# A recommendation tower on one core: the vectors of a tile stored field by field, read by the Gram matmuls at a stride

## The chip, the cores and the metric

The kernel runs on one core of a Trainium2 chip. The metric is the device time of one execution in microseconds (us). Every core has five engines with queues of their own: TensorE (PE in the profile, its weight loads PEld), VectorE (DVE), ScalarE (ACT), GpSimd (POOL) and SyncE (SP), which here only issues transfers. TensorE reads SBUF and writes PSUM.

## The reference

512 samples, each with one dense vector and 26 embedding vectors, all of 128 numbers. The 27 vectors of a sample are multiplied with one another, and the 351 products above the diagonal go through a small network with the dense vector:

```python
e = jnp.stack([tbl_0[ids[:, 0]], ..., tbl_25[ids[:, 25]]], axis=1)         # 512 x 26 x 128
combined = jnp.concatenate([dense_features[:, None, :], e], axis=1)         # 512 x 27 x 128
interactions = jnp.einsum('bnd,bmd->bnm', combined, combined)               # 512 x 27 x 27
z = jnp.concatenate([dense_features, interactions[:, _TRIU_I, _TRIU_J]], axis=1)
h = jnp.concatenate([z, dense_features], axis=1)
h = jnp.maximum(h @ W_top1 + b_top1, 0.0)
h = jnp.maximum(h @ W_top2 + b_top2, 0.0)
y = h @ W_top3
```

## The kernel before

The samples are cut into four tiles of 128. All arithmetic is float32 or its reduced form (fp32r) on TensorE. `vecs` holds, with the 128 dimensions of a vector along the partitions, all 27 vectors of all samples. It is filled in two ways, and read in one.

**Looked-up fields.** For nine small tables (`found`) the whole table is loaded (SP, L225), split into two fp32r parts (`high` by ACT at L369, `low` by DVE at L312), and multiplied on TensorE with one-hot rows (`pick`, L481). The one-hot rows are made by DVE (L316) and, the last chunk of each table, by ACT (L404 and L408) from the ids that TensorE has spread over the partitions (`wanted`). The result, one field of up to four tiles, lies in PSUM (`top`, also called `picked`), and ACT copies it into `vecs` (`place_picked`, shown as L369 vecs<-top). Table m+2 is requested once `low` of table m is made.

**Gathered fields.** GpSimd gathers the rows of the 17 other fields by indirect DMAs, tile after tile (L268); the dense features count as field 0. `GROUPS` puts the 18 into eight groups of one to four. TensorE transposes a group into one of two PSUM banks (`turned`, L499), and a copy places it in `vecs` (`place`): for tile 0 by ACT, for the later tiles even groups by DVE (L280) and odd ones by ACT (L369 vecs<-turned). TensorE can't transpose the next group of the same bank until the copy is done.

**The Gram matmuls.** For each sample of a tile, `grams(t, h)` multiplies the sample's 27 vectors with themselves, for half h of the samples, 64 of them in one call (L515). Four samples in a row go to four quadrants of 32 PSUM partitions. The profile shows each such float32 matmul as two weight loads and two matmuls, 1024 of each in all.

**After the Gram matmuls.** For each half, ACT copies the products out of PSUM into `pair_dots` in 16 small copies (`lay_under`, L369 pair_dots<-gram), and DVE lays others over them in 16 predicated copies (`lay_over`, L340), quadrant by quadrant behind ACT. Then TensorE multiplies with the first layer's weights (`dense_products` L523, `pair_products` L532), with the transposes of the next tile set in between; the second and third layer (L548, L556) of a tile run beside the Gram work of the next. The order of each engine's work is written out by hand: on TensorE per tile grams(t, 0), the second layer's first half of tile t-1, grams(t, 1), its second half, for tile 0 the ninth `pick`, then dense products, transposes, third layer, pair products.

Of the kernel before, what the change touches and what calls it, by code (L numbers as in the profile page):

```python
# [1 line left out]

# [10 lines left out]
P = 128  # L38
# [4 lines left out]
N = FIELDS + 1  # L43
# [22 lines left out]
def groups_before(t, n, b=None):  # L66

    each = [len(GROUPS)] + [len(GROUPS) - 1] * (t - 1) if t else []
    return sum(len([i for i in range(many) if b is None or i % 2 == b]) for many in each + [n])


def quadrant_slots(g):

    return min(RUN, SLOTS - RUN * g)
# [16 lines left out]
def dlrm(nc, dense, ids, tables, w1, pair_weights, over_rows, b1, w2, b2, w3, out):  # L91
    batch = dense.shape[0]
    tiles = batch // P
# [7 lines left out]
    first_tile = [0] * len(FOUND) + [1]  # L101
    width = [batch - P * t for t in first_tile]
# [3 lines left out]
    with ctx:  # L106
        def sb(name, shape, dt=F32):
            return ctx.enter_context(nc.sbuf_tensor(name, shape, dt))
# [4 lines left out]
        def sem(name):  # L113
            return ctx.enter_context(nc.semaphore(name))
# [2 lines left out]
        ids16 = sb("ids16", [P, tiles, len(found)], F16)  # L117
        dense_sb = sb("dense_sb", [P, tiles, P])
        rows = sb("rows", [P, tiles, len(GATHERED), P])
        vecs = sb("vecs", [P, tiles, P, N])  # L120
        dense_t = sb("dense_t", [P, tiles, P])
        pair_dots = sb("pair_dots", [P, RUN, P])
        h1 = sb("h1", [P, u1, P])
# [29 lines left out]
        sent_ids, picked = acc, top  # L153
# [26 lines left out]
        picked_placed = sem("picked_placed")  # L180
        transposed = sem("transposed")
        placed = [sem(f"placed_from_bank{b}") for b in range(2)]
# [15 lines left out]
        def parts(m):  # L198

            columns = CHUNKS[m] * P  # L200
            return [slice(0, columns // 2), slice(columns // 2, columns)] if m == 0 else [slice(0, columns)]
# [5 lines left out]
        def vector_chunks_before(m):  # L207

            return sum(n - 1 for n in CHUNKS[:m])

        def chunk_rows(m, c):

            return onehot[:, m % 2, c * width[m]:(c + 1) * width[m]]
# [59 lines left out]
        def place(eng, copy, t, n):  # L273

            first, many = GROUPS[n]
            eng.wait_ge(transposed, groups_before(t, n) + 1)
            src = turned[n % 2][:, 0:many * P].rearrange("d (n p) -> d n p", n=many)
            if first == 0:
                copy(dense_t[:, t, :], src[:, 0, :])
            copy(vecs[:, t, :, first:first + many].rearrange("d p n -> d n p"), src).then_inc(placed[n % 2], 1)  # L280

        def gram_cells(h, q, first, many):

            return gram[h][Q * q:Q * q + Q, 0:HALF * N].rearrange("k (p c) -> k c p", c=N)[:, first:first + many, :]

        def dot_cells(h, q, g, first, many):

            return pair_dots[Q * g:Q * g + Q, first:first + many, Q * q + HALF * h:Q * q + HALF * h + HALF]

        @block.vector  # L290
        def _(dve):
# [32 lines left out]
            def place_mine(t, groups):  # L324
                for n in groups:
                    if n % 2 == 0:
                        place(dve, dve.tensor_copy, t, n)
# [38 lines left out]
        @block.scalar  # L366
        def _(act):
            def copy(dst, src):
                return act.activation(dst, src, ACT.Copy)  # L369

            def place_picked(m):
                act.wait_ge(rows_picked, m + 1)
                v = found[m] + 1
                copy(vecs[:, first_tile[m]:, :, v].rearrange("d t p -> d (t p)"),
                     picked[m % 2][:, 0:width[m]]).then_inc(picked_placed, 1)
                for n in AFTER_PICK.get(m, []):
                    place(act, copy, 0, n)

            def split(m, n):

                if n < len(parts(m)) - 1:
                    act.wait_ge(first_half_loaded, 16)
                else:
                    act.wait_ge(table_loaded[m % 2], m // 2 * 16 + 16)
                if m >= 2:

                    act.wait_ge(rows_picked, m - 1)
                columns = parts(m)[n]
                copy(high[:, m % 2, columns], table[:, m % 2, columns]).then_inc(high_made, 1)

            for m in range(len(found)):
                split(m, 0)
                act.wait_ge(ids_sent, m + 1)
                if m >= 2:

                    act.wait_ge(onehot_made, vector_chunks_before(m - 1))
                copy(wanted[:, m % 2, 0:width[m]], sent_ids[m % 2][:, 0:width[m]]).then_inc(wanted_made, 1)
                for n in range(1, len(parts(m))):
                    split(m, n)

                act.wait_ge(minus_row_made, 2)
                act.wait_ge(wanted_made, m + 1)
                last_chunk = CHUNKS[m] - 1
                act.activation(distance[:, 0:width[m]], wanted[0:height, m % 2, 0:width[m]], ACT.Abs,  # L404
                               bias=minus_row[0:height, int(m >= len(FOUND)), last_chunk:last_chunk + 1]
                               ).then_inc(distance_made, 1)
                act.wait_ge(distance_made, m + 1)
                act.activation(chunk_rows(m, last_chunk), distance[:, 0:width[m]], ACT.Relu, scale=-1.0,  # L408
                               bias=one[0:height, :]).then_inc(last_chunk_made, 1)
                if m >= 1:  # L410
                    place_picked(m - 1)
            act.wait_ge(weights_loaded, WEIGHTS * 16)

            def place_mine(t, groups):
                for n in groups:
                    if n % 2 == 1:
                        place(act, copy, t, n)

            place_mine(1, AFTER_PICKS)
            def lay_under(t):  # L420

                for h in range(2):

                    act.wait_ge(gram_done, t * 2 + h + 1)
                    for q in range(NQ):
                        for g in range(NQ):
                            w = quadrant_slots(g)
                            last = copy(dot_cells(h, q, g, 0, w), gram_cells(h, q, FOLD + RUN * g, w))
                        last.then_inc(laid_under, 1)

            def second_layer(t):

                for v in range(u2):
                    act.wait_ge(layer2_done, t * u2 + v + 1)
                    act.activation(h2[:, v, :], top[v][:, 0:P], ACT.Relu, bias=b2_sb[:, v:v + 1]).then_inc(relu2, 1)  # L435

            for t in range(tiles):
                lay_under(t)
                if t == 0:
                    place_picked(len(FOUND))  # L440
                if t:
                    second_layer(t - 1)
                if t + 1 < tiles:
                    place_mine(t + 1, AFTER_DENSE[t] + sum(AFTER_BLOCK[t][:half], []))

                act.wait_ge(layer1_done, t * 2 + 1)
                for u in range(half):
                    last = act.activation(h1[:, u, :], acc[0][:, u * P:(u + 1) * P], ACT.Relu,
                                          bias=b1_sb[:, u:u + 1])
                last.then_inc(relu1[0], 1)  # L450
                if t + 1 < tiles:
                    place_mine(t + 1, sum(AFTER_BLOCK[t][half:], []))
            second_layer(tiles - 1)

        @block.tensor
        def _(pe):
# [45 lines left out]
            def grams(t, h):  # L502

                if h == 0:

                    pe.wait_ge(picked_placed, len(FOUND) + int(t >= first_tile[-1]))
                    for b in range(2):
                        pe.wait_ge(placed[b], groups_before(t + 1, 0, b))
                    if t:

                        pe.wait_ge(laid_over_all, t * 2)
                for m in range(HALF):
                    for q in range(NQ):
                        p = Q * q + HALF * h + m
                        last = pe.matmul(gram[h][Q * q:Q * q + N, m * N:(m + 1) * N],  # L515
                                         vecs[:, t, p, :], vecs[:, t, p, :], start=True, stop=True)
                last.then_inc(gram_done, 1)

            def dense_products(t):
# [111 lines left out]
```

## Time and profile before

| what | value |
|---|---|
| median of 3 runs | 127.21 us |
| lowest and highest | 125.4 and 127.36 us |
| span of the profiled execution | 123.9 us |
| granted TensorE clock, mean | 0.986 |

The span runs from the first to the last instruction of one execution; the time of a run holds what lies around it as well. The profiled execution has no time of its own listed beside its span, so its distance to the runs is that of the span: 3.3 us under the median. Engines work side by side, so busy times don't add up to the span. A row with "x32" merges consecutive instructions of one kind, and its second number is the time from the first one's start to the last one's end.

### The profile page before, as it was taken

How to read it: one execution, taken by the hardware profiler on the slowest of the kernel's cores; microseconds unless marked ns; L12 is line 12 of the kernel's file. 1: busy time of each engine (PE TensorE's matmuls, PEld its weight loads, DVE VectorE, ACT ScalarE, POOL GpSimd, SP SyncE). 2: the span in 40 equal slices, each digit the busy share in tenths (PEclk: the TensorE clock that was granted, in tenths of full speed). 3: DMA queues.
4: the chain of work that ended last, by engine and by line, in shares of the span. 5: the costliest groups of instructions: out<-in, count | busy, mean ns of one | idle time of the engine just before them, and what ended most of it. 6: DMA issues, size and time to landing. Idle time of an engine off the chain costs nothing.

```text
span 123.9 us, 3839 instructions
## 1 busy us (share of the span) xinstructions
PE 96.5 (78%) x1551; PEld 81.5 (66%) x1551; DVE 80.5 (65%) x246; ACT 80.7 (65%) x209; POOL 74.3 (60%) x77
## 2 busy tenths in 40 slices
PE   4939887969794984694859999869997489746993
PEld 4837566848683663573759888758887469635890
DVE  5075395766939782909999743998529984499311
ACT  4072769999999755749599534994339955399111
POOL 3887887887788887878878787878787300000000
PEclk9999999999999999769999999999999999999999
DMA  1665554646443566772212121222121100000000
GB/s 40 172 169 181 195 189 163 214 161 206 157 167 127 149 210 157 198 197 61 68 49 64 42 67 49 64 48 64 45 66 49 46 0 5 5 5 0 0 0 1
DMA packets 6423, 11.92 MB, mean 96 GB/s; under 512 B 2643, under 2 KB 3155, under 8 KB 6406
## 3 DMA queue, kind: packets, MB, share of 16 engines
q1 hardware_dynamic: 4198, 7.16, 17.6%
q0 software_dynamic: 2208, 4.53, 14.4%
q8 instruction: 12, 0.20, 0.7%
q14 instruction: 5, 0.04, 0.1%
HBM read 11.68 MB, written 0.00 MB: 94 GB/s over the span
## 4 chain that ended last, share of the span: by engine, by line
DMA 27%; DVE 23%; ACT 23%; PE 20%; issue 5%; SPq 0%; DVEq 0%; ACTq 0%
DMA table<-in_tbl_dram 27%; ACT pair_dots L369 11%; DVE pair_dots L340 11%; PE acc L532 10%; ACT high L369 4%; ACT vecs L369 4%; PE gram L515 4%; DVE onehot L316 4%; DVE vecs L280 4%; DVE low L312 4%; PE turned L499 3%; PE top L548 2%; PE top L556 1%; ACT distance L404 1%; ACT h L435 1%
## 5 line engine op out<-in xcount | busy, mean ns | idle before, releaser
L268 POOL DMA_INDIRECT rows<-in_tbl_dram,ids_sb x69 | 73.4, 1064 | 22.0 <-issue 20.7
L481 PE MATMUL top<-onehot,high 125*128 125x512 f32 (+1 forms) x74 | 31.7, 428 | 10.9 <-DVE onehot L316 10.9
L369 ACT ACTIVATE pair_dots<-gram 32x64 f32<-32x64 f32 (+1 forms) x128 | 26.6, 208 | 12.0 <-PE gram L515 10.2
L340 DVE COPY_PREDICATED pair_dots<-over,gram 32x64 f32<-32x64 int32 (+2 forms) x128 | 27.0, 211 | 7.8 <-ACT pair_dots L369 6.0
L481 PE MATMUL top<-onehot,low 125*128 125x512 f32 (+1 forms) x74 | 30.8, 416 | 0.0
L316 DVE TENSOR_SCALAR onehot<-wanted,row 125x512 fp32r<-125x512 f16 (+1 forms) x65 | 26.1, 472 | 0.0
L481 PEld LDWEIGHTS top<-onehot,high 125*128 125x128 f32 x74 | 15.4, 209 | 15.5 <-issue 8.6
L312 DVE TENSOR_TENSOR low<-table,high 125x1024 fp32r<-125x1024 f32 (+2 forms) x10 | 11.5, 1151 | 20.2 <-ACT high L369 18.2
L369 ACT ACTIVATE high<-table 125x1024 fp32r<-125x1024 f32 (+2 forms) x10 | 10.0, 1004 | 15.0 <-DMA table<-in_tbl_dram 15.0
L515 PE MATMUL gram<-vecs 128*27 128x27 f32 x1024 | 12.9, 193 | 7.4 <-issue 6.0
L515 PEld LDWEIGHTS gram<-vecs 128*27 128x27 f32 x1024 | 10.9, 104 | 9.7 <-issue 8.8
L481 PEld LDWEIGHTS top<-onehot,low 125*128 125x128 f32 x74 | 15.5, 210 | 2.5
L369 ACT ACTIVATE vecs<-turned 128x256 f32<-128x256 f32 (+3 forms) x17 | 12.9, 819 | 6.3 <-PE turned L499 6.2
L532 PE MATMUL acc<-pair_dots,w_pair 128*128 128x128 f32 (+1 forms) x128 | 16.7, 278 | 0.3 <-DVE pair_dots L340 0.3
L532 PEld LDWEIGHTS acc<-pair_dots,w_pair 128*128 128x128 f32 (+1 forms) x128 | 15.3, 192 | 1.2 <-DVE pair_dots L340 1.2
L280 DVE COPY vecs<-turned 128x512 f32<-128x512 f32 (+2 forms) x12 | 10.2, 852 | 4.1 <-PE turned L499 4.1
L499 PE MATMUL turned<-ident,rows 128*128 128x128 f32 x69 | 10.5, 276 | 0.3
L369 ACT ACTIVATE vecs<-top 128x512 f32<-128x512 f32 (+1 forms) x9 | 10.6, 1175 | 0.0
L548 PE MATMUL top<-h,w_sb 128*128 128x128 f32 x64 | 9.0, 286 | 0.2 <-issue 0.2
L499 PEld LDWEIGHTS turned<-ident,rows 128*128 128x128 f32 x69 | 8.1, 141 | 1.3 <-DVE vecs L280 0.7
L548 PEld LDWEIGHTS top<-h,w_sb 128*128 128x128 f32 x64 | 7.7, 191 | 0.6 <-issue 0.4
L404 ACT ACTIVATE distance<-wanted,minus_row 125x512 f32<-125x512 f16 (+1 forms) x9 | 6.4, 708 | 0.7
(34 smaller groups left out, 54.1 us busy)
## 6 DMA issues: line engine op xcount, KB each, us to landing
table<-in_tbl_dram SPq DMA_DIRECT2D x7, 500.0 KB
rows<-in_tbl_dram,ids_sb POOLq DMA_INDIRECT x69, 5.1
w_pair<-pair_weights SPq DMA_DIRECT2D x4, 256.0 KB, 8.3
table<-in_tbl_dram SPq DMA_DIRECT2D x1, 625.0 KB
w_sb<-in_W_top_dram SPq DMA_DIRECT2D x1, 512.0 KB, 7.8
table<-in_tbl_dram SPq DMA_DIRECT2D x2, 250.0 KB
dense_sb<-in_r_dense_features_dram SPq DMA_DIRECT2D x1, 256.0 KB, 11.6
w_dense<-in_W_top_dram SPq DMA_DIRECT2D x1, 256.0 KB, 4.1
```

What stands on the lines that cost most here:

```text
L268: pool.indirect_dma_start(out=rows[:, t, n, :], out_offset=None, in_=tables[f], in_offset=bass.IndirectOffsetOnAxis(ap=ids_sb[:, t, f:f + ...
L280: copy(vecs[:, t, :, first:first + many].rearrange("d p n -> d n p"), src).then_inc(placed[n % 2], 1)
L312: dve.tensor_tensor(low[:, m % 2, columns], table[:, m % 2, columns], high[:, m % 2, columns], ALU.subtract).then_inc(low_made, 1)
L316: dve.tensor_scalar(chunk_rows(m, c), wanted[0:height, m % 2, 0:width[m]], row[0:height, int(m >= len(FOUND)), c:c + 1], None, ALU.is_equa ...
L340: last = dve.copy_predicated(dot_cells(h, q, g, j, w - j), rows_over.to_broadcast([Q, w - j, HALF]), gram_cells(h, q, RUN * g + j - 1, w - j))
L369: return act.activation(dst, src, ACT.Copy)
L404: act.activation(distance[:, 0:width[m]], wanted[0:height, m % 2, 0:width[m]], ACT.Abs, bias=minus_row[0:height, int(m >= len(FOUND)), las ...
L481: last = pe.matmul(picked[m % 2][:, 0:width[m]], part[:, m % 2, c * P:(c + 1) * P], chunk_rows(m, c), start=(c == 0 and part is high), sto ...
L499: last = pe.transpose(turned[n % 2][:, (v - first) * P:(v - first + 1) * P], src, ident[:, :])
L515: last = pe.matmul(gram[h][Q * q:Q * q + N, m * N:(m + 1) * N], vecs[:, t, p, :], vecs[:, t, p, :], start=True, stop=True)
L532: last = pe.matmul(acc[u // half][:, u % half * P:(u % half + 1) * P], w_pair[0:k, j, u * P:(u + 1) * P], pair_dots[0:k, j, :], start=Fals ...
L548: last = pe.matmul(top[v][:, 0:P], w2_sb[:, u, v * P:(v + 1) * P], h1[:, u, :], start=(u == 0), stop=(u == u1 - 1))
```

## The change

`vecs` was [128 partitions, tile, sample, 27 fields]: the 27 numbers of a sample on a partition lay next to each other, and a field's samples 27 elements (108 bytes) apart. It becomes [128 partitions, tile, 27 fields, sample]: a field's 128 samples lie next to each other, and a sample's 27 fields 128 elements (512 bytes) apart. The copies into `vecs` write runs of 128 adjacent elements in place of single elements at a stride; both operands of the Gram matmuls are read at a stride of 512 bytes in place of 108 adjacent bytes. No instruction is added, taken away or moved on any engine, and no wait changes.

```diff
-        vecs = sb("vecs", [P, tiles, P, N])
+        vecs = sb("vecs", [P, tiles, N, P])
...
             if first == 0:
                 copy(dense_t[:, t, :], src[:, 0, :])
-            copy(vecs[:, t, :, first:first + many].rearrange("d p n -> d n p"), src).then_inc(placed[n % 2], 1)
+            copy(vecs[:, t, first:first + many, :], src).then_inc(placed[n % 2], 1)
...
                 v = found[m] + 1
-                copy(vecs[:, first_tile[m]:, :, v].rearrange("d t p -> d (t p)"),
-                     picked[m % 2][:, 0:width[m]]).then_inc(picked_placed, 1)
+                copy(vecs[:, first_tile[m]:, v, :],
+                     picked[m % 2][:, 0:width[m]].rearrange("d (t p) -> d t p", p=P)).then_inc(picked_placed, 1)
...
                         last = pe.matmul(gram[h][Q * q:Q * q + N, m * N:(m + 1) * N],
-                                         vecs[:, t, p, :], vecs[:, t, p, :], start=True, stop=True)
+                                         vecs[:, t, :, p], vecs[:, t, :, p], start=True, stop=True)
```

## Rows read from the trace of the kernel before

**Rows 1.** The page: busy times, and the chain that ended last by engine.

```profile
PE 96.5 (78%) x1551; PEld 81.5 (66%) x1551; DVE 80.5 (65%) x246; ACT 80.7 (65%) x209; POOL 74.3 (60%) x77
...
DMA 27%; DVE 23%; ACT 23%; PE 20%; issue 5%; SPq 0%; DVEq 0%; ACTq 0%
```

**Rows 2.** Timeline of ACT, table phase: start us, us, instructions, [idle before, releaser].

```profile
18.76 1.06 ACT L369 ACTIVATE high<-table 125x1024 fp32r<-125x1024 f32 x1 [1.32 <-DMA table<-in_tbl_dram]
...
24.62 1.08 ACT L369 ACTIVATE high<-table 125x1024 fp32r<-125x1024 f32 x1
...
40.98 1.06 ACT L369 ACTIVATE high<-table 125x1024 fp32r<-125x1024 f32 x1 [0.57 <-DMA table<-in_tbl_dram]
...
54.48 1.27 ACT L369 ACTIVATE high<-table 125x1280 fp32r<-125x1280 f32 x1 [2.62 <-DMA table<-in_tbl_dram]
```

**Rows 3.** Timeline of DVE, from the last table to tile 0.

```profile
57.26 3.06 DVE L316 TENSOR_SCALAR onehot<-wanted,row 125x384 fp32r<-125x384 f16 x9
...
60.84 1.17 DVE L280 COPY vecs<-turned 128x512 f32<-128x512 f32 x1
```

**Rows 4.** Timeline of all engines, tile 0 to tile 1.

```profile
60.71 7.12 ACT L369 ACTIVATE pair_dots<-gram 32x64 f32<-32x64 f32 x32 [1.37 <-PE gram L515]
61.83 7.25 DVE L340 COPY_PREDICATED pair_dots<-over,gram 32x48 f32<-32x48 int32 x32
63.83 0.42 PE L481 MATMUL top<-onehot,high 125*128 125x384 f32 x1
67.20 0.34 PE L481 MATMUL top<-onehot,low 125*128 125x384 f32 x1
69.13 1.16 PE L532 MATMUL acc<-pair_dots,w_pair 128*128 128x128 f32 x8 [0.26 <-DVE pair_dots L340]
```

**Rows 5.** Groups by form: the Gram matmuls and their loads.

```profile
L515 PE MATMUL gram<-vecs 128*27 128x27 f32 x1024 | 12.9, 193 | 7.4 <-issue 6.0 <-DVE vecs L280 0.5
L515 PEld LDWEIGHTS gram<-vecs 128*27 128x27 f32 x1024 | 10.9, 104 | 9.7 <-issue 8.8
```

**Rows 6.** Timeline: the Gram bursts of tiles 0 to 3, and who follows.

```profile
58.65 3.39 PE L515 MATMUL gram<-vecs 128*27 128x27 f32 x219 [1.80 <-issue]
74.03 1.81 PE L515 MATMUL gram<-vecs 128*27 128x27 f32 x128
75.89 6.20 ACT L369 ACTIVATE pair_dots<-gram 32x64 f32<-32x64 f32 x28 [3.40 <-PE gram L515]
89.70 1.81 PE L515 MATMUL gram<-vecs 128*27 128x27 f32 x128
91.86 7.10 ACT L369 ACTIVATE pair_dots<-gram 32x64 f32<-32x64 f32 x32 [3.28 <-PE gram L515]
105.92 2.12 PE L515 MATMUL gram<-vecs 128*27 128x27 f32 x229 [0.55 <-DVE vecs L280]
107.23 7.10 ACT L369 ACTIVATE pair_dots<-gram 32x64 f32<-32x64 f32 x32 [2.15 <-PE gram L515]
```

**Rows 7.** Groups by form: copies that write `vecs` at a stride.

```profile
L369 ACT ACTIVATE vecs<-top 128x512 f32<-128x512 f32 x8 | 9.6, 1204 | 0.0
L280 DVE COPY vecs<-turned 128x512 f32<-128x512 f32 x6 | 7.0, 1170 | 2.4 <-PE turned L499 2.3
L280 DVE COPY vecs<-turned 128x128 f32<-128x128 f32 x3 | 1.2, 412 | 1.8 <-PE turned L499 1.8
```

**Rows 8.** Groups by form: the nearest copies that write adjacent elements.

```profile
L369 ACT ACTIVATE dense_t<-turned 128x128 f32<-128x128 f32 x1 | 0.3, 348 | 0.0
L369 ACT ACTIVATE high<-table 125x512 fp32r<-125x512 f32 x2 | 1.3, 630 | 4.9 <-DMA table<-in_tbl_dram 4.9
L279 DVE COPY dense_t<-turned 128x128 f32<-128x128 f32 x3 | 0.9, 292 | 0.6 <-PE turned L499 0.6
```

**Rows 9.** Timeline, tile 2 to 3: a transpose that waits for a copy; an unbroken run of matmuls.

```profile
85.23 0.14 PEld L499 LDWEIGHTS turned<-ident,dense_sb 128*128 128x128 f32 x1 [0.24 <-DVE vecs L280]
115.37 3.84 PE L532 MATMUL acc<-pair_dots,w_pair 128*128 128x128 f32 x32
```

## The prediction

> **What bounds the kernel now.** I read the page first, for busy shares and the chain [rows 1]. No engine is busy more than 78% of the span, and the chain that ended last passes through DMA, DVE, ACT and PE in turn. So no total decides: the kernel has to be cut into stages, each with its own last wait.
>
> The table phase runs to 58.65 us, where the first Gram matmul starts. In ACT's timeline the second and the sixth table are waited for, and the last lands at 54.48 us [rows 2]. Between those two waits ACT starts table 3 with no idle time, 5.86 us after table 2, while four tables take (40.98 - 18.76) / 4 = 5.56 us each. The loads set the pace, with ACT level with them in the middle. Then DVE is the last in line: one-hot rows to 60.3 us, a weight sum, and a copy into `vecs` of 1.17 us, right behind which its laying-over begins at 61.83 us [rows 3, 4].
>
> In the tile phase a tile is a fixed relay: first half of the Gram matmuls, 7.1 us of small copies on ACT with DVE about 1 us behind, then pair products and the next tile's transposes on PE [rows 4, 6]. The first Gram half lies bare on the path, since ACT waits for it: from the first matmul to ACT's start it is 2.06, 1.86, 2.16 and 1.31 us in tiles 0 to 3 [rows 6]. The second half hides behind ACT's first sixteen copies, 7.10 / 2 = 3.55 us.
>
> **Part 1: the copies become shorter.** DVE writing `vecs` takes 412 ns for 128 elements and 1170 ns for 512, so 758 / 384 = 1.97 ns an element at the stride [rows 7]. Adjacent elements cost ACT (630 - 348) / 384 = 0.73 ns each [rows 8]; for its copies of 512 elements I take 610 ns (under 630, which is a copy out of SBUF) where 1204 ns stand now, 0.59 us less. DVE's copy of 128 adjacent elements takes 292 ns, 0.12 us less than the strided one [rows 7, 8]; for 512 I put 292 + 384 x 1.04 = 690 ns, 0.48 us less (1.04 ns is DVE's cost if it handles one element per cycle, an estimate between ACT's 0.73 and the strided 1.97; with either the saving is 0.60 or 0.12 us).
>
> What of it is on the path:
> - Table phase: ACT saves about 0.6 us for each looked-up field and 0.5 us for each group of up to two, up to 1.5 us a table. But the loads wait for nothing that ACT gives except the request for the table after next. Bounds: nothing, if the loads are bound by themselves, or 1.5 us, if one table's whole saving brings the later requests forward and the loads follow. I take 0.5, near the lower end, as ACT waits for the data at tables 2, 6 and 8.
> - Tile 0: DVE's last copy before laying over, 0.48 us. The first Gram matmul also starts 0.58 us earlier, at 58.05 us, since ACT's copy of the eighth field is before it.
> - Between tiles: in tile 2 to 3 and its like, PE can't transpose into a bank before DVE's copy of 1.17 us is over, and the pair products already queued don't fill the time (the weight load at 85.23 us was released by that copy [rows 9]). I count 0.3 us for tile 1 and 0.5 us each for tiles 2 and 3, for the wait and the last copy before the Gram matmuls.
>
> Sum of part 1: 0.5 + 0.48 + 0.3 + 0.5 + 0.5 = 2.3 us.
>
> **Part 2: the Gram matmuls read at a stride.** No row shows TensorE reading SBUF at a stride, so its price is bounded by others. First, what a pair of records costs now. Tile 3's first half is 128 of each kind and is through in 1.31 us, less the 0.19 us that one takes [rows 5, 6]: 1.12 / 128 = 8.75 ns. An unbroken run of pair products has 32 in 3.84 us, with 128 columns: (3.84 - 0.28) / 32 = 111 ns, or 0.87 ns a column [rows 9]. At that rate 27 columns take 23.4 ns. Since the Gram record takes 8.75, about three of the four quadrants work side by side, and with all four the array would need 5.9 ns. So there is slack of 2.9 ns a record before a slower read shows.
>
> The lower bound is no penalty. The next is half speed in each quadrant: 2 x 5.9 = 11.7 ns. The upper bounds come from rows 7: a lone element at a stride costs SBUF 1.97 ns when DVE writes it. If TensorE's read has that price, the 0.87 ns a column (I read it as two passes of 0.43 ns) become 2 x 1.97, and a record takes 27 x 3.94 / 4 = 27 ns with four quadrants side by side, 106 ns with none. If an element is fetched once for both passes, it is 13 ns and 53 ns.
>
> I take 27 ns: the strided writes are the only lone accesses in SBUF that the trace has, and that the quadrants work side by side is measured here. A first half then takes G = 128 x 27 / 1000 + 0.19 = 3.65 us. What this adds:
> - Tile 0: 58.05 + 3.65 = 61.7 us for ACT's start, 1 us late, but DVE came late anyway. PE decides: the second half ends at 65.2 us, the ninth table's `pick` takes 67.54 - 63.83 = 3.7 us, dense products and four transposes 1.35 us, together 70.25 us where 69.13 us stands now [rows 4]. +1.1 us, which contains the 0.48 us saved above, so +1.6 beside part 1.
> - Tile 1: +1.8 us for the first half. The second half with eight records of the second layer between (0.9 us) ends 8.0 us after the start; ACT wants it at 3.65 + 3.55 = 7.2 us. +0.8 us more.
> - Tile 2: 3.65 - 2.16 = +1.5, and again +0.8 us.
> - Tile 3: 3.65 - 1.31 = +2.3 us; nothing stands between the halves there, so no more.
>
> Sum of part 2: 1.6 + 2.6 + 2.3 + 2.3 = 8.8 us. Net: 8.8 - 2.3 = +6.5 us. On the profiled execution that is 123.9 + 6.5 = 130.4 us of span; on the median 127.21 + 6.5 = 133.7 us.
>
> The trace shows three quadrants' worth of work at once, as said. [...]
>
> **Rivals.**
> A. The read at a stride is cheap. At half speed a record takes 11.7 ns, at 13 ns with one fetch for both passes: G is 1.7 to 1.9 us. Tiles 1 and 2 are at that already (they have pauses that the profile calls issue [rows 5]), tile 3 pays 0.4 to 0.6 us, so the net is -1.8 us: 125.4 us. With no penalty at all it is -2.3 us or a little better: 124.7 us. This is the side on which it is faster; it holds if the record stays under about 17 ns. For it: the slack of 2.9 ns a record, and pauses that would absorb more. Against it: both ACT and DVE lose half their rate or more at a stride. [...]
>
> B. The quadrants no longer work side by side, because lone elements of four streams get in one another's way in SBUF. Each nanosecond a record above 27 costs 128 x 2 halves x 4 tiles = 1.02 us, as both halves are bare by then. At 53 ns: 6.5 + 26.6 = +33 us, 160 us. At 106 ns: +87 us, 215 us. For it: four streams with 27 lone elements each ask for far more accesses than now. Against it: the trace has no sign of four readers disturbing one another.
>
> C. The copies don't get shorter (the time is that of PSUM, not of the stride). Then part 1 is 0 and the time is 136 us with my price, 129 us with rival A's 13 ns. Rows 8 speak against it.
>
> **How the numbers follow.** A measurement of this kernel can tell a change of about 2%, 2.5 us. My forecast (records of 20 to 35 ns, 129 to 142 us) gets 0.37. Rival A gets 0.32, 0.12 of it for no penalty or nearly none, which is just at 2% faster. Rival B gets 0.28, half of it beyond 161 us. C gets 0.03. The likeliest single value is 133.7 us. The range has to reach to rival A on one side and to the milder form of B on the other: 124.5 to 161 us. Faster by over 2%: 0.1; within 2%: 0.24; slower: 0.66.
>
> **What would show it.** In the profile after: the copies of 512 elements near 0.6 (ACT) and 0.7 us (DVE); a Gram burst of 128 records of 3.5 us and ACT's wait for it about 1.5 to 2.3 us longer; in tiles 1 and 2 a second wait of ACT between its sixteenth and seventeenth copy; the last table still waited for, at 54 us. I am wrong if bursts stay under 2 us (rival A) or go over 5 us (rival B).

## The result, and the profile after

| kernel | median us | lowest to highest | span of the profiled execution |
|---|---|---|---|
| before | 127.28 | 125.4 to 128.41 | 123.9 |
| changed | 137.19 | 136.78 to 138.22 | 135.4 |

The changed kernel takes 1.087 times as long, with an interval of 1.080 to 1.093. The forecast was 133.7 us, 1.05 times. The kernel before was run once more here than in the table ahead of the prediction. Some executions of a kernel are a few per cent slower than its others, mostly at a lower granted TensorE clock (the kernel before, beside pad4, from 125.42 us at 0.972 to 131.88 us at 0.934); the medians and ranges hold all of them, every ratio with its interval only the fast ones.

The groups by form show both parts of the change (line, engine, operation, shapes, count, busy us and mean ns, idle before):

```profile
L490 PE MATMUL gram<-vecs 128*27 128x27 f32 x1024 | 26.0, 291 | 2.6 <-issue 2.6
L490 PEld LDWEIGHTS gram<-vecs 128*27 128x27 f32 x1024 | 25.4, 211 | 3.5 <-issue 3.0
...
L344 ACT ACTIVATE vecs<-top 128x512 f32<-128x512 f32 x8 | 4.6, 578 | 0.0
...
L255 DVE COPY vecs<-turned 128x512 f32<-128x512 f32 x6 | 4.1, 688 | 3.0 <-PE turned L474 2.9
...
L255 DVE COPY vecs<-turned 128x128 f32<-128x128 f32 x3 | 0.9, 292 | 2.5 <-PE turned L474 2.5
```

The copies fell from 1204 to 578 ns and from 1170 to 688 ns [rows 7]. The Gram matmuls keep PE busy for 26.0 us where it was 12.9 us, and their pauses for "issue" fell from 6.0 to 2.6 us, of which 2.17 us stand ahead of tile 0's burst [rows 5]. The bursts and who waits for them, from the timeline of TensorE and then of ACT:

```profile
59.78 6.34 PE L490 MATMUL gram<-vecs 128*27 128x27 f32 x256 [2.17 <-issue]
...
75.60 1.16 PE L507 MATMUL acc<-pair_dots,w_pair 128*128 128x128 f32 x8 [1.09 <-DVE pair_dots L315]
...
80.14 3.32 PE L490 MATMUL gram<-vecs 128*27 128x27 f32 x128
...
115.24 6.35 PE L490 MATMUL gram<-vecs 128*27 128x27 f32 x256 [0.43 <-issue]
```

```profile
56.19 1.27 ACT L344 ACTIVATE high<-table 125x1280 fp32r<-125x1280 f32 x1 [3.98 <-DMA table<-in_tbl_dram]
...
59.60 4.08 ACT L344 ACTIVATE vecs<-turned 128x384 f32<-128x384 f32 x1
...
83.55 3.55 ACT L344 ACTIVATE pair_dots<-gram 32x64 f32<-32x64 f32 x16 [4.57 <-PE gram L490]
87.91 3.55 ACT L344 ACTIVATE pair_dots<-gram 32x64 f32<-32x64 f32 x16 [0.81 <-PE gram L490]
...
118.67 7.12 ACT L344 ACTIVATE pair_dots<-gram 32x64 f32<-32x64 f32 x32 [4.44 <-PE gram L490]
```

A first half now takes 83.55 - 80.14 = 3.41 us to ACT's start in tile 1 and 3.43 us in tile 3, where it was 1.86 and 1.31 us [rows 6]. ACT also waits 0.81 us between its sixteenth and seventeenth copy in tile 1, and not at all there in tile 3. This much was foreseen.

What was not foreseen stands in tile 0. ACT's copy of 384 elements at 59.60 us takes 4.08 us, and elsewhere 0.49 us. In the timelines of DVE and of GpSimd, at the same time:

```profile
59.00 8.22 DVE L291 TENSOR_SCALAR onehot<-wanted,row 125x384 fp32r<-125x384 f16 x9
67.15 0.67 DVE L296 TENSOR_TENSOR w_dense<-w_dense,w_again 128x512 f32<-128x512 f32 x1
67.75 0.67 DVE L255 COPY vecs<-turned 128x512 f32<-128x512 f32 x1
68.36 7.19 DVE L315 COPY_PREDICATED pair_dots<-over,gram 32x48 f32<-32x48 int32 x32
```

```profile
58.81 1.10 POOL L243 DMA_INDIRECT rows<-in_tbl_dram,ids_sb  x1 [0.30 <-issue]
60.21 8.43 POOL L243 DMA_INDIRECT rows<-in_tbl_dram,ids_sb  x1 [0.30 <-issue]
```

DVE's nine one-hots take 8.22 us where 3.06 us stood [rows 3], and GpSimd's instruction 8.43 us and not 0.95. Of these, the one-hots and GpSimd's instruction were not changed at all, and ACT's copy should only have become shorter. All three lie beside the Gram burst of 59.78 to 66.12 us. GpSimd is a case of its own: beside the bursts of tiles 1 and 2 its instructions take at most 1.58 us, which one takes in the kernel before too. Each of its instructions of over 2.5 us stands beside a slow DVE instruction, in this run and in the others with slow reads, so the runs don't tell whether it waits for TensorE's reads or behind DVE.

Where the 11.5 us of span went, in three stretches: the last table is there at 56.19 us, 1.7 us later than before [rows 2]; from it to tile 0's first pair products 75.60 - 56.19 = 19.41 us, before 69.13 - 54.48 = 14.65 [rows 2, 4], so 4.8 us more; from there to the end 59.8 and 54.8 us, 5.0 us more. The 4.8 us are DVE's: its one-hots take 5.2 us more and its copy ahead of the laying-over about 0.4 less. TensorE's clock was low there too (granted 0.57 from 68 to 72 us), and the ninth `pick` took 73.03 - 67.88 = 5.15 us where it was 67.38 - 63.83 = 3.55; but TensorE still waited 1.09 us for DVE behind it, so that cost nothing on top.

### The profile page after: what moved, and what is told of

Its sections match the earlier page's. It is cut to its first block, busy times and chain, and to the rows that moved or that the text cites. A ratio compares the mean times of both kernels' runs of the same rounds, so it can differ in the third digit from the quotient of the medians.

```text
span 135.4 us, 3839 instructions
## 1 busy us (share of the span) xinstructions
PE 108.8 (80%) x1551; PEld 96.3 (71%) x1551; DVE 86.7 (64%) x246; ACT 73.8 (54%) x209; POOL 81.2 (60%) x77
## 4 chain that ended last, share of the span: by engine, by line
DMA 33%; PE 31%; DVE 16%; ACT 15%; issue 4%; SPq 0%; DVEq 0%
DMA table<-in_tbl_dram 33%; PE gram L490 12%; PE acc L507 11%; ACT pair_dots L344 10%; DVE onehot L291 6%; DVE pair_dots L315 5%; DVE low L287 4%; ACT high L344 4%; PE top L523 3%; PE turned L474 2%; PE top L531 2%; ACT h L410 1%; DVE vecs L255 0%; DVE w_dense L296 0%; SPq L202 0%
## 5 line engine op out<-in xcount | busy, mean ns | idle before, releaser
L243 POOL DMA_INDIRECT rows<-in_tbl_dram,ids_sb x69 | 80.3, 1163 | 21.8 <-issue 20.7
L315 DVE COPY_PREDICATED pair_dots<-over,gram 32x64 f32<-32x64 int32 (+2 forms) x128 | 27.7, 217 | 9.3 <-ACT pair_dots L344 7.6
L291 DVE TENSOR_SCALAR onehot<-wanted,row 125x512 fp32r<-125x512 f16 (+1 forms) x65 | 31.2, 591 | 0.0
L490 PE MATMUL gram<-vecs 128*27 128x27 f32 x1024 | 26.0, 291 | 2.6 <-issue 2.6
L490 PEld LDWEIGHTS gram<-vecs 128*27 128x27 f32 x1024 | 25.4, 211 | 3.5 <-issue 3.0
L287 DVE TENSOR_TENSOR low<-table,high 125x1024 fp32r<-125x1024 f32 (+2 forms) x10 | 11.5, 1146 | 22.3 <-ACT high L344 22.3
L507 PE MATMUL acc<-pair_dots,w_pair 128*128 128x128 f32 (+1 forms) x128 | 16.6, 278 | 1.1 <-DVE pair_dots L315 1.1
L344 ACT ACTIVATE vecs<-turned 128x256 f32<-128x256 f32 (+3 forms) x17 | 10.3, 632 | 8.7 <-PE turned L474 8.7
L336 DVE TENSOR_SCALAR h<-acc,b_sb 128x128 f32<-128x128 f32 x8 | 6.6, 1086 | 5.6 <-PE acc L507 5.5
L255 DVE COPY vecs<-turned 128x512 f32<-128x512 f32 (+2 forms) x12 | 6.2, 521 | 5.4 <-PE turned L474 5.4
```

The costliest lines, as they stand in the source:

```text
L243: pool.indirect_dma_start(out=rows[:, t, n, :], out_offset=None, in_=tables[f], in_offset=bass.IndirectOffsetOnAxis(ap=ids_sb[:, t, f:f + ...
L287: dve.tensor_tensor(low[:, m % 2, columns], table[:, m % 2, columns], high[:, m % 2, columns], ALU.subtract).then_inc(low_made, 1)
L291: dve.tensor_scalar(chunk_rows(m, c), wanted[0:height, m % 2, 0:width[m]], row[0:height, int(m >= len(FOUND)), c:c + 1], None, ALU.is_equa ...
L315: last = dve.copy_predicated(dot_cells(h, q, g, j, w - j), rows_over.to_broadcast([Q, w - j, HALF]), gram_cells(h, q, RUN * g + j - 1, w - j))
L336: last = dve.tensor_scalar(h1[:, u, :], acc[1][:, (u - half) * P:(u - half + 1) * P], b1_sb[:, u:u + 1], 0.0, ALU.add, ALU.max)
L507: last = pe.matmul(acc[u // half][:, u % half * P:(u % half + 1) * P], w_pair[0:k, j, u * P:(u + 1) * P], pair_dots[0:k, j, :], start=Fals ...
```

## The experiments

The spacing of two Gram records is worked out throughout as in the prediction, from tile 3: (time from the burst's start to ACT's first copy - 0.19 us) / 128. For the changed kernel that is (3.43 - 0.19) / 128 = 25.3 ns. (Two expectations put 24 ns for it.) The last column is the median of the kernel before on the same chip; the chips differ by up to 1.3 us there, so a kernel is best compared with the one beside it.

| run | stride of a sample's elements | record ns | nine one-hots us | median us | before, beside it |
|---|---|---|---|---|---|
| before | 4 bytes | 8.75 | 3.06 | | |
| block2 | 8 bytes | 8.8 | 3.1 | 126.22 | 126.99 |
| block4 | 16 bytes | 14.6 | 3.1 | 127.37 | 126.99 |
| block16 | 64 bytes | 17.7 | 3.1 | 129.47 | 126.99 |
| block32 | 128 bytes | 25.2 | 6.45 | 136.52 | 128.29 |
| block64 | 256 bytes | 24.8 | 8.24 | 137.15 | 128.29 |
| changed | 512 bytes | 25.3 | 8.22 | 137.19 | 127.28 |
| pad4 | 528 bytes | 14.6 | 3.06 | 127.08 | 126.99 |

**The two parts apart.** In copies_only the writes are the new ones, and the matmuls read adjacent elements; in reads_only the writes are the old ones, and the matmuls read at 512 bytes. Both read wrong elements, as many as before.

```diff
 copies_only, against the changed kernel (both operands)
-                                         vecs[:, t, :, p], vecs[:, t, :, p], start=True, stop=True)
+                                         vecs[:, t, :, :].rearrange("d n p -> d (n p)")[:, p * N:(p + 1) * N],
+                                         vecs[:, t, :, :].rearrange("d n p -> d (n p)")[:, p * N:(p + 1) * N], start=True, stop=True)
 reads_only, against the kernel before (both operands)
-                                         vecs[:, t, p, :], vecs[:, t, p, :], start=True, stop=True)
+                                         vecs[:, t, :, :].rearrange("d p n -> d (p n)").rearrange("d (n p) -> d n p", p=P)[:, :, p],
+                                         vecs[:, t, :, :].rearrange("d p n -> d (p n)").rearrange("d (n p) -> d n p", p=P)[:, :, p], start=True, stop=True)
```

> The copies write field by field as in the changed kernel, but each Gram matmul reads 27 adjacent elements of the tile for both operands (other elements than the right ones, the same number of them). My theory (two parts that add up: shorter copies gain about 2.3 us, the strided reads cost the rest): about 125 us, Gram records about 9 ns apart, the nine one-hot instructions of the last table 3.1 us. Rival (the copies don't matter, since the last table's landing sets the pace and was later in the changed kernel because of them): 127 us or more, and the last table lands at 56 us as in the changed kernel, where it landed at 54.5 before.

Measured: 126.4 us, 0.998 of before with an interval of 0.991 to 1.004, so no gain that can be told from none, where 125 was expected. The last table landed at 53.35 us; the rival's reason, that the shorter copies delay it, falls. The copies are as short as expected (579 and 690 ns). In the profiled execution the gain between tiles was partly taken back by TensorE's clock. In its timeline eight pair products take 1.91 us and not 1.06:

```profile
99.00 1.16 PE L508 MATMUL acc<-pair_dots,w_pair 128*128 128x128 f32 x8
...
100.72 1.91 PE L508 MATMUL acc<-pair_dots,w_pair 128*128 128x128 f32 x8
...
106.12 2.12 PE L490 MATMUL gram<-vecs 128*27 128x27 f32 x229 [0.43 <-issue]
```

The granted clock of that stretch (90 to 106 us) is 0.89 in this run's profile: 0.53 from 100 to 102 us, 0.62 from 102 to 104 us, and 1.00 from 96 to 100 and from 104 to 106 us. It was low a second time from 62 to 66 us (0.57), where the ninth `pick` took 67.72 - 62.62 = 5.10 us, so that the stretch from the last table to the first pair products became 69.05 - 53.35 = 15.70 us, 1.05 more than before. In the kernel before only one place was low, 50 to 56 us (0.72). In part, then, the gain was lost to the clock in this execution. In the runs that the ratio compares, the mean granted clock is 0.959 in the middle, and 0.97 for the kernel before; how much of the time that explains wasn't settled.

> The copies write sample by sample as before, but the Gram matmuls read both operands at a stride of 512 bytes (other elements than the right ones). Theory: the changed kernel's 137.2 us plus the 2.3 us of the lost shorter copies, about 139.5 us; DVE's nine one-hot instructions for the last table take about 8 us and not 3, because TensorE's lone reads keep DVE from SBUF. Rival (DVE's slow one-hots come from the new layout of the writes, or from chance): they take 3 us here, and the time is about 134 us.

Measured: 139.05 us, 1.10 of before. Theory borne out: the one-hots take 7.82 us with the old writes.

```profile
54.48 1.27 ACT L369 ACTIVATE high<-table 125x1280 fp32r<-125x1280 f32 x1 [3.42 <-DMA table<-in_tbl_dram]
...
57.26 7.82 DVE L316 TENSOR_SCALAR onehot<-wanted,row 125x384 fp32r<-125x384 f16 x9
...
58.33 6.46 ACT L369 ACTIVATE vecs<-turned 128x384 f32<-128x384 f32 x1
```

The changed kernel is 1.9 us faster than this one by the medians (137.19 against 139.05), which is what the shorter copies are worth beside slow reads.

**One operand at the stride.** In moving_only the stationary operand reads adjacent elements (the expression of copies_only), in weights_only the moving one.

```diff
 moving_only
-                                         vecs[:, t, :, p], vecs[:, t, :, p], start=True, stop=True)
+                                         vecs[:, t, :, :].rearrange("d n p -> d (n p)")[:, p * N:(p + 1) * N],
+                                         vecs[:, t, :, p], start=True, stop=True)
```

> As the changed kernel, but the stationary operand of the Gram matmuls is read from 27 adjacent elements (other ones than the right ones) and only the moving operand at the stride. Theory A (loads and matmuls run beside each other, each held to about 1.8 ns a lone element and pass): the record spacing stays near 24 ns and the time near 137 us. Theory B (both share one way into SBUF, whose accesses add up): the spacing falls to about 14 ns, DVE's one-hots are hurt half as much, and the time is about 129 us.

> As the changed kernel, but only the stationary operand is read at the stride, the moving one from 27 adjacent elements (other ones than the right ones). Theory A: spacing near 24 ns and 137 us. Theory B: about 14 ns and 129 us. If one of this and the run with only the moving operand at the stride is slow and the other not, the cost is that operand's alone.

Measured: 128.0 and 127.74 us, records 16.4 and 16.6 ns apart, one-hots 3.08 us in both. From moving_only's timelines:

```profile
59.10 3.08 DVE L291 TENSOR_SCALAR onehot<-wanted,row 125x384 fp32r<-125x384 f16 x9
...
106.69 3.83 PE L490 MATMUL gram<-vecs 128*27 128x27 f32 x229 [0.43 <-issue]
...
108.98 7.10 ACT L344 ACTIVATE pair_dots<-gram 32x64 f32<-32x64 f32 x32 [3.29 <-PE gram L490]
```

Theory A falls. B has the times and the spacing nearly right (14 ns expected), but not that half the reads do half the harm: one operand at the stride harms DVE not at all. So either operand alone costs little, and the two together bring the slow records (25.3 ns) and the held-up engines (one-hots 8.22 us).

**The distance.** The question is whether the price goes with the lone element or with the distance to the next. pad4 leaves four unused elements behind each field's 128, the blockB kernels keep B samples adjacent (the copies into `vecs` are changed to match, which is not shown):

```diff
 pad4
-        vecs = sb("vecs", [P, tiles, N, P])
+        vecs = sb("vecs", [P, tiles, N, P + 4])
 block2 (B = 2; block4, 16, 32, 64 alike)
-        vecs = sb("vecs", [P, tiles, N, P])
+        vecs = sb("vecs", [P, tiles, P // 2, N, 2])
...
-                                         vecs[:, t, :, p], vecs[:, t, :, p], start=True, stop=True)
+                                         vecs[:, t, p // 2, :, p % 2], vecs[:, t, p // 2, :, p % 2], start=True, stop=True)
```

> As the changed kernel, but a field's row is padded from 128 to 132 elements, so that the 27 elements of a sample lie 528 bytes apart and not 512. [...]

> Pairs of samples adjacent: the elements of a sample lie 8 bytes apart, the copies into vecs write pairs of adjacent elements at a distance of 216 bytes. [...] What this one tells is the price of the writes: near 0.6 us if a pair is enough for full speed, near 1.2 us if not.

> Four samples adjacent: a sample's elements lie 16 bytes apart and span 432 bytes. [...]

> Sixteen samples adjacent: a sample's elements lie 64 bytes apart and span 1728 bytes. [...]

pad4 decides it: 127.08 us, 1.002 of before (0.996 to 1.009). Sixteen bytes more between two elements take away the whole loss. Its timelines:

```profile
57.00 3.06 DVE L291 TENSOR_SCALAR onehot<-wanted,row 125x384 fp32r<-125x384 f16 x9
...
57.13 0.58 ACT L344 ACTIVATE vecs<-top 128x512 f32<-128x512 f32 x1
...
57.76 0.50 ACT L344 ACTIVATE vecs<-turned 128x384 f32<-128x384 f32 x1
...
104.38 3.40 PE L490 MATMUL gram<-vecs 128*27 128x27 f32 x229 [0.43 <-issue]
...
106.44 7.10 ACT L344 ACTIVATE pair_dots<-gram 32x64 f32<-32x64 f32 x32 [3.07 <-PE gram L490]
```

So the distance of 512 bytes makes the loss, and not the lone element alone. The lone element has a smaller part: at 528 bytes as at 16 a record costs 14.6 ns and not 8.75, and at 8 bytes it costs 8.8. So a read at 16 or 528 bytes from the next has a price of its own, 5.9 ns a record, and the distance of 512 bytes adds 10.7 more.

block2 is the fastest version: far below the changed kernel (126.2 us against 137.2), and against the kernel before 0.989 with an interval of 0.980 to 0.999, a gain of about 1% that is barely clear of none. ACT's copies of 512 take 640 ns in it, DVE's 691.

> 32 samples adjacent: a sample's elements lie 128 bytes apart. [...]

> 64 samples adjacent: a sample's elements lie 256 bytes apart. [...]

Both are as slow as 512 bytes (25.2 and 24.8 ns; 6.45 and 8.24 us for the one-hots). 64 bytes cost 17.7 ns. In the strides tried the price goes with what the stride leaves over 128 bytes: 24.8 to 25.3 ns where it leaves nothing (128, 256 and 512), 17.7 ns at 64, and 14.6 ns both at 16 and at 528, which leaves 16 too. What in SBUF makes it so wasn't shown. In every layout here the four samples that go to the four quadrants in a row also lie a multiple of 128 bytes apart; no run moved these streams apart, so their part in the harm is open. With two timed runs each their own times are less sure than the records in their profiles.

**Does DVE's loss come from the burst beside it?** grams_wait holds tile 0's Gram matmuls until DVE's one-hots are made:

```diff
                     if t:
 
                         pe.wait_ge(laid_over_all, t * 2)
+                    else:
+                        pe.wait_ge(onehot_made, vector_chunks_before(len(found)))
```

> The changed kernel with one wait more: TensorE begins tile 0's Gram matmuls only after DVE has made the nine one-hot chunks of the last table. Theory (the strided reads at 512 bytes keep DVE out of SBUF, which cost tile 0 about 5 us on the path): the nine one-hots take 3.1 us and not 8.2; tile 0's pair products start about 2 us earlier although the Gram matmuls start 2.3 us later, so about 135 us. Rival (DVE was slow for another reason, and the Gram matmuls' start is what counts): one-hots stay near 8 us, or the time rises to 139 us.

Measured: 136.96 us, beside 128.29 for the kernel before on that chip; the four runs fall into two pairs, 135.5 and 135.9 us and 138.0 and 139.3. The one-hots are back at 3.05 us, as the theory said, but most of the gain didn't come: from the last table to tile 0's first pair products it is 74.02 - 55.26 = 18.76 us, 0.65 less than in the changed kernel, where about 2 us were expected. The lower pair is near the expected 135 us, in part because the last table came 0.93 us earlier in the profiled one. The timelines of ACT and TensorE, and then of DVE, which shows why:

```profile
55.26 1.27 ACT L344 ACTIVATE high<-table 125x1280 fp32r<-125x1280 f32 x1 [3.94 <-DMA table<-in_tbl_dram]
...
74.02 1.16 PE L509 MATMUL acc<-pair_dots,w_pair 128*128 128x128 f32 x8 [1.09 <-DVE pair_dots L315]
```

```profile
58.11 3.05 DVE L291 TENSOR_SCALAR onehot<-wanted,row 125x384 fp32r<-125x384 f16 x9
61.08 4.03 DVE L296 TENSOR_TENSOR w_dense<-w_dense,w_again 128x512 f32<-128x512 f32 x1
64.50 2.41 DVE L255 COPY vecs<-turned 128x512 f32<-128x512 f32 x1
66.77 7.20 DVE L315 COPY_PREDICATED pair_dots<-over,gram 32x48 f32<-32x48 int32 x32
```

The weight sum, 0.67 us in the changed kernel, takes 4.03 us, and the copy 2.41 and not 0.69: the wait passed on to what stood next in the queue beside the burst.

**Which accesses are harmed.** In the changed kernel ACT's copies into `pair_dots` run beside the second half's matmuls and are not slowed (3.55 us for sixteen). `pair_dots` lies at the same place within 512 bytes as `vecs`, and half 0's columns lie 64 bytes from those that TensorE then reads (samples 0 to 15 of each 32 belong to half 0, the others to half 1). The kernel called shifted moves `pair_dots` by 64 bytes:

```diff
+        spare0 = sb("spare0", [P, 16])
         pair_dots = sb("pair_dots", [P, RUN, P])
+        spare1 = sb("spare1", [P, P - 16])
```

> The changed kernel with pair_dots moved by 64 bytes in SBUF (an unused strip of 16 elements before it and one of 112 behind it, so all other tensors keep their place within 512 bytes). In the changed kernel ACT's copies into pair_dots for half 0 lie, within each 128 bytes, in the other 64 bytes than those TensorE reads for half 1, and they are not slowed (3.55 us for sixteen). [...] Rival (ACT's short writes are never disturbed, only long ones are): 3.55 us and 137 us.

Measured: 147.93 us, 1.148 of before (1.134 to 1.162), 10.7 us above the changed kernel for 64 bytes, and about as much above block64, which ran beside it. The copies beside the second half slow down: in tile 2 a single one takes up to 0.93 us where 0.22 is the middle one, and all 32 in a row take 9.3 us (7.1 us before). DVE's, behind them, take 9.55 us in tiles 1 and 2. ACT's timeline:

```profile
83.16 9.27 ACT L346 ACTIVATE pair_dots<-gram 32x64 f32<-32x64 f32 x32 [4.61 <-PE gram L492]
...
104.78 9.29 ACT L346 ACTIVATE pair_dots<-gram 32x64 f32<-32x64 f32 x32 [4.29 <-PE gram L492]
...
125.84 9.36 ACT L346 ACTIVATE pair_dots<-gram 32x64 f32<-32x64 f32 x32 [4.45 <-PE gram L492]
```

The rival falls: short writes are harmed too when they fall on those 64 bytes of each 128 from which TensorE then reads (in tile 3 9.36 us for 32 copies, and 7.12 in the changed kernel). The author had expected longer copies there and 1 to 3 us more; direction and place were right, the size was more than three times that. The slower copies make up 5 us of it (from the first to the last of a tile 9.3 us where the changed kernel has 7.9, 7.9 and 7.1). Some of the rest is TensorE's clock (tile 3's 32 pair products take 5.47 us where 3.84 us is usual, at a granted clock of 0.50 from 137 to 139 us); how much wasn't separated.

## Why the prediction was right or wrong

**Part 1, the copies.** 610 and 690 ns were put, 578 and 688 measured. The 690 rest on 1.04 ns an element for DVE. The kernel before shows that figure in DVE's `low`, (1493 - 695) / 768 = 1.04 ns, and the changed kernel's copies have (688 - 292) / 384 = 1.03. From the groups by form of the kernel before:

```profile
L312 DVE TENSOR_TENSOR low<-table,high 125x1280 fp32r<-125x1280 f32 x1 | 1.5, 1493 | 3.0 <-ACT high L369 3.0
L312 DVE TENSOR_TENSOR low<-table,high 125x512 fp32r<-125x512 f32 x2 | 1.4, 695 | 3.4 <-ACT high L369 3.4
```

Between pair products and the next Gram matmuls 1.3 us were expected in all. Before it was 74.03 - 69.13, 89.70 - 84.03 and 105.92 - 100.00 us; after it is 80.14 - 75.60, 97.44 - 92.47 and 115.24 - 109.76: 0.36, 0.70 and 0.44, together 1.5 us. The 0.48 us of tile 0 show in pad4 and block2, where DVE isn't held up: 14.24 us from the last table to the first pair products in both, 0.41 less than before. The 0.5 us in the table phase can't be confirmed: the last table lands between 53.35 and 57.63 us in copies_only, moving_only, weights_only and the changed kernel, which are the same up to there. The changed kernel's 1.7 us in that stretch is that scatter as far as the runs show. The whole 2.3 us didn't appear as time: copies_only has 0.998 of before, and its interval ends at 0.991, which is 1.2 us.

**Part 2, the record.** 27 ns were forecast, 25.3 measured, G of 3.65 us against 3.41 to 3.43. The second wait in tiles 1 and 2 was put at 0.8 us and is 0.81 and 0.78; tile 3 has none, as said. From tile 0's pair products to the end 7.2 - 1.3 = +5.9 us were forecast and +5.0 measured. But the reason given was wrong. The price was taken from lone writes, as the price of any lone element. A lone read costs 14.6 ns a record (pad4, block4), near the 13 ns that the prediction gave for one fetch and left to rival A; that there is one fetch wasn't shown. The rest, 10.7 ns, comes from the distance, a multiple of 128 bytes, which the prediction never weighed. That the two came to nearly the same figure is chance. The two passes of 0.43 ns a column were the author's reading of 0.87; what the kernel before shows is that the fp32r matmuls of a `pick` take half as long a column, (25.31 - 22.34) / 13 = 0.228 us for 512 columns, 0.45 ns each. From the timeline of TensorE:

```profile
22.34 0.39 PE L481 MATMUL top<-onehot,high 125*128 125x512 f32 x1
...
25.31 0.39 PE L481 MATMUL top<-onehot,low 125*128 125x512 f32 x1
```

**The step that failed** is tile 0: "1 us late, but DVE came late anyway. PE decides", +1.1 us. It took DVE's work as independent of what TensorE reads. The stretch grew by 4.8 us, since DVE's one-hots, ahead of its laying-over, took 8.22 - 3.06 = 5.2 us longer beside the burst at 512 bytes, and PE then waited 1.09 us for DVE. These 3.7 us too few are the largest part of what the forecast of +6.5 us lacks against the 11.5 us of span; the table phase lacks another 2.2 (0.5 less forecast, 1.7 more measured), and the tile phase had 0.9 too much.

**Rival A** had the right price for a lone read, near pad4's and block4's 14.6 ns, but not the time that it gave for it: both are at before's level (1.002, pad4's interval 0.996 to 1.009), and not 1.4% faster as 125.4 us would be, since part 1's gain didn't appear as time. **Rival B** said that four streams of lone elements would get in one another's way. Whether they do is open, as no run moved them apart; with both operands at 512 bytes a record takes 25.3 ns, and its 53 ns didn't come. Its objection, that the trace has no sign of readers disturbing one another, was true of a trace without strided reads and proved nothing. **Rival C** fell with the copies' 578 ns. Its second figure was summed wrongly: with 13 ns a record and no gain from the copies it comes to 127.2 + 0.5 = 127.7 us and not 129; nothing rests on it.

## What to carry to other kernels

When a tensor's layout is turned so that TensorE reads it at a stride, look at the stride in bytes modulo 128, not only at whether the elements are adjacent: here records took 24.8 to 25.3 ns at 128, 256 and 512 bytes and 14.6 ns at 16 and 528; with both operands at the stride, 528 bytes cost nothing in the end and 512 cost 8.7%. A power of two as the inner size is the natural choice, and from 32 float32 elements on (128 bytes) it was the worst of those tried; a pad of 16 bytes, or pairs kept adjacent, was enough. Neither bought much: pad4 is level with the kernel before, block2 about 1% under it. And when an engine slows down in instructions that nobody changed, look at what another engine reads at that moment: DVE's one-hots took 8.22 us for 3.06 beside the burst of reads at 512 bytes.

## What the runs showed of the hardware

- A lone element costs a write more than a read: ACT's copy of 512 elements takes 1204 ns with lone elements, 640 with pairs, 580 with four adjacent, so 1.2 ns more for each lone one. A Gram record of 27 elements takes 8.75 (before), 8.8 (block2) and 14.6 ns (block4) with 4, 8 and 16 bytes from one element to the next, 0.2 ns more for each at 16 bytes.
- Both operands of a matmul read at 128, 256 or 512 bytes take records to 25.2, 24.8 and 25.3 ns, and instructions of DVE and ACT beside the burst take longer: in the changed kernel DVE's one-hots 8.22 us for 3.06, one ACT copy 4.08 us for 0.49. ACT's copies into `pair_dots` beside the second half's matmuls keep their 3.55 us for sixteen there; moved by 64 bytes, onto the same 64 bytes of each 128, all 32 take 9.27 us for 7.1 (shifted). One GpSimd indirect DMA instruction took 8.43 us for 0.95, for TensorE's reads or for DVE's wait (which, the runs don't tell). With one operand at 512 bytes the one-hots take 3.08 us and records 16.4 and 16.6 ns (moving_only, weights_only).
- These slow records don't follow TensorE's clock: the changed kernel's burst of tile 0 takes 6.34 us with a granted clock of 0.50 from 62 to 64 us, that of tile 3 6.35 us at 1.00.
- What in SBUF makes 128 bytes count wasn't shown: that the price goes with what the stride leaves over 128 bytes is an inference from the strides in the table (24.8 to 25.3 ns at 128, 256 and 512 bytes, 17.7 at 64, 14.6 at 16 and at 528) and the shifted kernel. No run has a stride of 32 bytes.
